# First layer: who makes the bf16 parts of K's second half

**Profile.** How to read it: one execution, slowest core, us unless ns; L and a number is a source line. 1 busy time by engine, 2 the same in 40 slices (tenths; PEclk the granted TensorE clock), 3 DMA queues, 4 the chain that set the end, 5 groups by cost and what they waited for, 6 DMA issues and landing times.

```text
span 523.4 us, 8961 instructions
## 1 busy us (share of the span) xinstructions
PE 429.0 (82%) x3584; PEld 311.1 (59%) x3584; DVE 354.1 (68%) x550; ACT 266.2 (51%) x571; POOL 105.0 (20%) x70
## 2 busy tenths in 40 slices
PE   0177687998787898475989998999789979999997
PEld 0124355665554485332854373444678869999996
DVE  4952977778486965499852838277464499777872
ACT  4314545775758344261313071455785066777762
POOL 4010000001057100073000408025300022333300
PEclk9999978999899599768899998999899989999999
DMA  5599333444230026200560000000930097640000
GB/s 212 141 288 321 122 91 88 113 122 123 70 89 1 1 59 275 51 0 0 209 276 0 2 0 2 0 0 6 360 119 3 0 328 259 218 162 1 2 2 20
DMA packets 27305, 54.11 MB, mean 103 GB/s; under 512 B 5017, under 2 KB 17529, under 8 KB 23930
## 3 DMA queue, kind: packets, MB, share of 16 engines
q1 hardware_dynamic: 27264, 53.54, 32.2%
HBM read 40.65 MB, written 0.26 MB: 78 GB/s over the span
## 4 chain that ended last, share of the span: by engine, by line
PE 55%; DVE 29%; ACT 6%; issue 6%; DMA 2%; POOL 1%; SPq 0%; DVEq 0%; ACTq 0%; POOLq 0%
PE ps L1218 17%; PE ps L1039 8%; DVE mx L1612 7%; PE ps L854 4%; PE ps L810 3%; PE ps L841 3%; DVE reg_b L1401 2%; DVE reg_a L1401 2%; PE ps L1183 2%; DVE reg_a L1313 2%; PE ps L949 1%; ACT reg_b L625 1%; PE ps L1173 1%; PE ps L1172 1%; PE ps L968 1%
## 5 line engine op out<-in xcount | busy, mean ns | idle before, releaser
L1612 DVE TENSOR_REDUCE mx<-ps 128x1 f32<-128x1024 f32 x64 | 76.8, 1221 | 44.3 <-PE ps L810 35.3
L625 ACT ACTIVATE reg_b<-ps 128x512 f32<-128x512 f32 x128 | 75.4, 598 | 46.8 <-PE ps L841 26.8
L841 PE MATMUL ps<-qreg,reg_b 98*128 98x128 bf16 x512 | 50.3, 236 | 4.9 <-ACT reg_b L625 3.7
L1039 PE MATMUL ps<-reg_b,xT 128*128 128x512 f32 x96 | 49.9, 644 | 0.0
L1218 PE MATMUL ps<-part_a 128*128 128x256 f32 x384 | 48.2, 283 | 0.4 <-DVE part_a L1757 0.4
L841 PEld LDWEIGHTS ps<-qreg,reg_b 98*128 98x128 bf16 x512 | 38.2, 106 | 15.8 <-ACT reg_b L625 6.7
L1218 PEld LDWEIGHTS ps<-part_a 128*128 128x128 f32 x384 | 46.9, 192 | 0.6 <-DVE part_a L1757 0.6
L854 PE MATMUL ps<-reg_b 128*32 128x128 f32 x1024 | 47.0, 305 | 0.0
L810 PE MATMUL ps<-reg_b,qreg 96*128 96x512 bf16 x96 | 37.1, 455 | 11.9 <-DVE mx L1612 9.2
L760 ACT ACTIVATE reg_a<-ps,b 128x256 f32<-128x256 f32 x64 | 30.2, 472 | 23.7 <-PE ps L1218 23.6
L1218 PE MATMUL ps<-part_a,part_b 128*128 128x256 f32 x288 | 37.5, 290 | 1.5 <-DVE part_a L1729 0.6
(11 more groups left out here) (278 smaller groups left out, 878.4 us busy)
## 6 DMA issues: line engine op xcount, KB each, us to landing
reg_b<-in_w SPq DMA_DIRECT2D x16, 512.0 KB, 7.6
reg_b<-in_w SPq DMA_DIRECT2D x8, 1024.0 KB, 6.9
reg_b<-reg_b SPq DMA_DIRECT2D x56, 128.0 KB, 2.8
reg_b<-in_w_qkv SPq DMA_DIRECT2D x3, 2048.0 KB, 13.4
reg_b<-reg_a SPq DMA_DIRECT2D x40, 128.0 KB, 2.5
reg_a<-in_ctxK SPq DMA_DIRECT2D x4, 1024.0 KB, 6.8
reg_a<-in_ctx SPq DMA_DIRECT2D x2, 2048.0 KB, 9.7
reg_a<-in_ctxT SPq DMA_DIRECT2D x2, 2048.0 KB, 10.0
```

The source lines that it names most:

```text
L625: sc.activation(pT[n % 3], score_b[n % 2], ACT.Exp).then_inc(S("exp_done"), 1)
L841: mm = pe.matmul(cols, kS[g % 3][0:SROWS, c // 8, j, P * (c % 8):P * (c % 8 + 1)], qT[b][0:SROWS, HPG * hg + j, :], start=not last, stop=True)
L1039: mm = pe.matmul(bank(b, n % 2), xT[b][:, i, :], w_qkv[:, j, i, 512 * n:512 * (n + 1)], start=False, stop=i == KD - 1)
L1612: ve.reduce_max(mx[:, piece // 2, piece % 2:piece % 2 + 1], score_a[m % 2].rearrange("p i k -> p (i k)"), X_AXIS).then_inc(S("max_done"), 1)
```

**Timings so far.**

| | before |
|---|---|
| time, median of 3 runs | 527.75 us (525.65 to 529.73) |
| the profiled execution: time, span | 525.38 us, 523.4 us |
| PE (TensorE matmul) busy | 429.0 us, 82% |
| DVE (VectorE) busy | 354.1 us, 68% |
| ACT (ScalarE) busy | 266.2 us, 51% |
| POOL (GpSimd) busy | 105.0 us, 20% |
| mean granted TensorE clock | 0.935 |
| DVE row maxima of all groups (`mx`, L1612) | 76.8 us, 64 of 1221 ns |
| chain of waits, by engine | PE 55%, DVE 29%, ACT 6%, issue 6% |

**Computes.**

```
scores = jnp.einsum('bhqd,bhkd->bhqk', qh, kh) / math.sqrt(hd)
scores = jnp.where(causal, scores, MASKED_BIAS)
attn = jax.nn.softmax(scores, axis=-1)
out = jnp.einsum('bhqk,bhkd->bhqd', attn, vh)
...
x = x + _L0_xattn_ref(_layernorm(x, axis=-1), ctx_2048, ctx_2048)
x = x + _L0_attn_ref(_layernorm(x, axis=-1), L0_attn_A_log, L0_attn_D, L0_attn_W_xproj)
```

**Patch.** For batch 1 alone, VectorE no longer makes any part of K, and the work goes head by head (four heads, 128x1024 elements each) rather than in two pairs (128x2048). ScalarE makes part 1 beside chunks 9, 11, 13 and 15 of group 0 (before: two casts beside chunks 10 and 14) and part 2 beside chunks 7, 9, 11 and 13 of group 1 (before: VectorE). GpSimd makes the first differences once group 1's `nm` is done, and the second ones once group 2's `nm` is done. The DMAs of batch 1 wait for as many parts as there now are.

```diff
@@ sync
-                    sp.wait_ge(S(f"k{part + 1}_done"), 2 * (b + 1))
+                    sp.wait_ge(S(f"k{part + 1}_done"), (2, 2 + HPG)[b])
@@ gpsimd
+            def late_residue(j):
+                pool.wait_ge(S("k1_done"), 2 + j + 1)
+                pool.tensor_tensor(ctxK[:, 1, j, :], ctxK[:, 1, j, :], ks3[1][0][:, j, :], ALU.subtract)\
+                    .then_inc(S("kres_done"), 1)
+
+            def late_part3(j):
+                pool.wait_ge(S("kres_done"), 2 + j + 1)
+                pool.wait_ge(S("k2_done"), 2 + j + 1)
+                pool.tensor_tensor(ks3[1][2][:, j, :], ctxK[:, 1, j, :], ks3[1][1][:, j, :], ALU.subtract)\
+                    .then_inc(S("k3_done"), 1)
...
                 pool.tensor_copy(va[g % 2][:, :, :, 0:HD0], src).then_inc(S("va_ready"), 1)
+                if g == 1:
+                    pool.wait_ge(S("nm_done"), 2)
+                    for j in range(HPG):
+                        late_residue(j)
+                if g == 2:
+                    pool.wait_ge(S("nm_done"), 3)
+                    for j in range(HPG):
+                        late_part3(j)
@@ scalar
             def key_part1(n):
...
-                if b == 1:
-                    sc.wait_ge(S("k3_done"), 2)
...
+            def late_part1(j):
+                sc.wait_ge(S("k3_done"), 2)
+                sc.wait_ge(S(f"ctxK_in{2 + j // 2}"), 16)
+                sc.copy(ks3[1][0][:, j, :], ctxK[:, 1, j, :]).then_inc(S("k1_done"), 1)
+
+            def late_part2(j):
+                sc.wait_ge(S("kres_done"), 2 + j + 1)
+                sc.copy(ks3[1][1][:, j, :], ctxK[:, 1, j, :]).then_inc(S("k2_done"), 1)
...
-            beside = {(0, 10): [(key_part1, 2)], (0, 14): [(key_part1, 3)], (3, 9): [(state_rates,)], ...
+            beside = {(0, 9): [(late_part1, 0)], (0, 11): [(late_part1, 1)], (0, 13): [(late_part1, 2)], (0, 15): [(late_part1, 3)],
+                      (1, 7): [(late_part2, 0)], (1, 9): [(late_part2, 1)], (1, 11): [(late_part2, 2)], (1, 13): [(late_part2, 3)],
+                      (3, 9): [(state_rates,)], ...
@@ vector
-            def key_part2(n):
-                b, pair = divmod(n, 2)
-                ve.wait_ge(S("kres_done"), n + 1)
-                ve.tensor_copy(ks3[b][1][:, 2 * pair:2 * pair + 2, :], ctxK[:, b, 2 * pair:2 * pair + 2, :])\
-                    .then_inc(S("k2_done"), 1)
...
-            beside = {(1, 4): [(key_residue, 2)], (1, 6): [(key_part2, 2)], (2, 0): [(key_part3, 2)],
-                      (2, 2): [(key_residue, 3)], (2, 4): [(key_part2, 3)], (2, 6): [(key_part3, 3)],
-                      (3, 8): [(masked_weight, 0)], ...
+            beside = {(3, 8): [(masked_weight, 0)], ...
```

More of the change, by code:

```diff
@@ L593, in state_rates @@
                 sc.activation(ea[:, :, :], a_log[:, :, :], ACT.Exp).then_inc(S("ea_done"), 1)
-            beside = {(0, 10): [(key_part1, 2)], (0, 14): [(key_part1, 3)], (3, 9): [(state_rates,)], (4, 1): [(weigh_masked, 0)], (4, 10): [(transposed_x, 1, 0)],
+            beside = {(0, 9): [(late_part1, 0)], (0, 11): [(late_part1, 1)], (0, 13): [(late_part1, 2)], (0, 15): [(late_part1, 3)],
+                      (1, 7): [(late_part2, 0)], (1, 9): [(late_part2, 1)], (1, 11): [(late_part2, 2)], (1, 13): [(late_part2, 3)],
+                      (3, 9): [(state_rates,)], (4, 1): [(weigh_masked, 0)], (4, 10): [(transposed_x, 1, 0)],
                       (4, 12): [(copy_z, 0)], (5, 0): [(softplus_exp, 0)], (5, 1): [(softplus_log, 0)], (6, 2): [(decay_exp, 0, 0)],
@@ L1593, in score_max @@
                                         ALU.mult, ALU.mult).then_inc(S("nb_done"), 1)
-            beside = {(1, 4): [(key_residue, 2)], (1, 6): [(key_part2, 2)], (2, 0): [(key_part3, 2)],
-                      (2, 2): [(key_residue, 3)], (2, 4): [(key_part2, 3)], (2, 6): [(key_part3, 3)],
-                      (3, 8): [(masked_weight, 0)], (5, 2): [(normalise, 0)], (5, 3): [(ln_stats, 1, 0)],
+            beside = {(3, 8): [(masked_weight, 0)], (5, 2): [(normalise, 0)], (5, 3): [(ln_stats, 1, 0)],
                       (5, 4): [(ln_apply, 1, 0)], (5, 8): [(step_magnitude, 0)], (6, 2): [(split_maps, 0)],
```

**Estimate beforehand.** VectorE was taken to set the pace in the two stages that the change touches. The gains 3.3 + 4.6 - 1.5 + 0.8 = 7.2 us, less some 0.5 us later, led to 521.0 us, range 517.5 to 526.5.

**Outcome.** The kernel now needs 1.6% less time.

| | before | after |
|---|---|---|
| time, median | 527.7 us (525.65 to 529.73) | 518.69 us (515.1 to 520.68) |
| the profiled execution: span | 523.4 us | 516.8 us |
| DVE busy | 354.1 us | 344.4 us |
| ACT busy | 266.2 us | 269.2 us |
| POOL busy | 105.0 us | 121.6 us |

The medians differ by 9.0 us. The ratio of the times is 0.9839 (95% interval 0.9803 to 0.9875), which is 8.5 us of the 527.7 us. The forecast was 521.0 us, range 517.5 to 526.5.

A forecast was written before the change was run, and what follows sets the result against it.

The forecast's parts named there:

- VectorE's pieces show nearly one to one: 3.3 us in stage 0: Stage 0, ahead of group 1's `nm`: 3.5 us leave VectorE's chain and about 3.3 us show as gain.
- Stage 1 without VectorE's 8.1 us would last 15.8 us, like the next one: Stage 1, ahead of group 2's `nm`: without VectorE's 8.1 us of pieces it lasts 15.8 us, a gain of 4.6 us.
- ScalarE's casts take 1.5 us back: Stage 1: four added ScalarE casts, each about half of 1.89 us, ahead of exponentials, cost 1.5 us.
- The clock gives 0.8 us back in stage 2: Stage 2 starts with a shorter wait and perhaps a better clock, gaining 0.8 us more.
- GpSimd takes 9.1 us for four subtractions and is just in time: Second four subtractions: near 80 to 89 us, last DMAs land near 92, TensorE wants group 4's keys near 93.
- The way to the other side, GpSimd twice as slow beside the maxima: K's third part ends near 98 us, group 4's scores start some 8 us late; time about 529 us.
- What follows moves earlier, less 0.5 us: After the first layer: everything moves earlier with the gain of the first stages, less some 0.5 us.

The follow-up runs named there:

- the second comparison: The changed kernel, unchanged, run once more and compared with the kernel before: 517.59 us, ratio 0.9873 (0.9816 to 0.993).

**Why the prediction was right, and where a step missed.**

The main cause of the measured gain (9.0 us between the medians, ratio 0.9839; 6.75 us, ratio 0.9873, when the changed kernel was run again) is that VectorE lost 3.5 us of work ahead of group 1's row maxima being done and 8.1 us ahead of group 2's. TensorE can't start a group's chunks before these maxima are done. The forecast had this mechanism, and its 521.0 us (6.7 us less) came close; that its sum met the first profile's to 0.1 us was luck, as two errors in it nearly cancelled. Two profiles of the changed kernel, the first one and that of the second comparison, show it stage by stage. Stage g goes from TensorE's start of group g's chunks to its start of the next group's:

| stage | before | forecast gain | gain, first profile | gain, second profile |
|---|---|---|---|---|
| 0 (maxima of group 1) | 23.69 us | 3.3 us | 4.0 us | 4.3 us |
| 1 (maxima of group 2) | 20.39 us | 4.6 - 1.5 = 3.1 us | 1.8 us | 4.4 us |
| 2 (maxima of group 3) | 15.79 us | 0.8 us | 1.4 us | 1.4 us |
| sum | | 7.2 us | 7.2 us | 10.0 us |

- **VectorE's pieces show nearly one to one: 3.3 us in stage 0.** Right, and a little small. From VectorE's first maximum in stage 0 to the next start of TensorE there were 14.07 us before and 10.25 us in both profiles of the changed kernel, 3.8 us less; 0.57 us of that is a wait of VectorE for scores that only the kernel before has, and without it the 3.3 us of the forecast are left. The rest of the 4.0 and 4.3 us comes from how soon the first scores were there: in the head of the stage eight 98x128 matmuls took 1.03 us, later 0.61 us, and this slow pace ended at another moment in each profile. With the pieces left out and made by nobody, stages 0 and 1 lasted 18.98 and 14.69 us, 4.7 and 5.7 us under the kernel before. With two subtractions of 2.28 us put back on VectorE alone, stage 0 went from 19.67 to 23.10 us (14.49 us instead of 10.25 from the first maximum on, so 4.24 us for 4.56 us of work), TensorE's wait for the maxima from 1.80 to 6.04 us, and the ratio to 0.994 (0.9894 to 0.9987), against 0.9839 (0.9803 to 0.9875) and 0.9873 (0.9816 to 0.993) without them.
- **Stage 1 without VectorE's 8.1 us would last 15.8 us, like the next one.** This step of the sum was wrong. The 15.79 us were themselves taken at a mean clock of 0.89; at full clock a stage without extra work is 14.4 to 14.7 us. So the term had to be 5.7 us ahead of what is given back, not 4.6 us.
- **ScalarE's casts take 1.5 us back.** Right: at full clock the stage lasts 15.99 us with the four casts and 14.63 us without them (one profile), 1.36 us; against the 14.69 us of the kernel with VectorE's pieces left out it is 1.30 us. A cast of half the size took 1.04 us, a little over half of the 1.89 us of a whole one.
- **The clock gives 0.8 us back in stage 2.** In stage 2 it was 1.4 us: TensorE enters that stage without a wait, the clock is 1.00 throughout, where the kernel before has 0.89 behind a wait of 2.45 us, and the stage is 14.43 us in every profile of the changed kernel. What the forecast left out is stage 1: the change leaves 1.80 us of the wait of 2.91 us ahead of it, and behind it the first profile has 6.17 us at 0.50 (4.53 us before the change). That execution lost 2.6 us by it: 18.62 us against the 15.99 us of another execution of the same kernel at clock 1.00. The forecast sum met the first profile's because this loss and the gains that were taken too small (0.7 us in stage 0, 1.1 in stage 1, 0.6 in stage 2) nearly cancelled. With the clock at 1.00 the same three stages gained 10.0 us.
- **GpSimd takes 9.1 us for four subtractions and is just in time.** 8.4 us, and in time. The forecast had GpSimd as the last in this chain. It was the DMA queue: the last subtraction ended (88.5 us) 2.8 us before the queue was through with the transfers of parts 1 and 2. The keys were nearly as tight as forecast: they landed near 94.3 us (estimated from the last issue and its 2.4 us to landing) and TensorE took them at 96.04 us, where the forecast had 92 and 93. Stage 1 lasted 14.63 us with GpSimd's subtractions and 14.69 us without them.
- **The way to the other side, GpSimd twice as slow beside the maxima.** It didn't come: 2.09 us for one of 128x1024, the maxima beside them took 1.22 or 1.23 us each, and the mean of all maxima was 1221 ns in both kernels. The Trainium skill ("SBUF — State Buffer", Who interferes with whom) says that on this chip a VectorE reduction never contends with GpSimd for the port that they share; the trace agrees in these 1.22 and 1.23 us.
- **What follows moves earlier, less 0.5 us.** Right in the first profile: the changed kernel was 7.1 us ahead after stage 2, 6.4 us at TensorE's start of the eighth group and 6.6 us at the end. Where the rest of the medians' 9.0 us comes from isn't known; whole times of one kernel spread over 5 us (515.1 to 520.68 us), and the clock in later stages differs between executions (stage 4 lasted 18.86 us at 0.91 in one profile of the changed kernel and 17.58 us at 1.00 in the other).

**What to carry to other kernels.**

Work that sits in an engine's queue ahead of the result on which the next stage waits is worth its full length there, however idle that engine is in the mean (VectorE was busy 68% of the span before the change). Look for an engine that has room in just that stretch, and price what it gives back by that engine's own waits: four casts of 1.04 us on ScalarE cost 1.36 us of the stage.
When one stage is taken as the measure of another, compare their granted clocks first; 15.79 us at 0.89 and 14.44 us at 1.00 were nearly the same work (TensorE had 227 and 228 matmuls). The granted clock isn't enough alone: it read 1.00 in the head of stage 0 while the matmuls ran at the slow pace, so look at the time of one matmul as well. And before a stage's length is put down to an edit, look whether its clock repeats in a second execution.

**What the runs showed of the hardware.**

- **The clock's fall in one and the same wait is not fixed by the program.** Over a wait of 1.80 us in an unchanged kernel the granted clock fell to 0.50 for 6.17 us in one execution, and stayed at 1.00 in another; in a kernel that differs only by an early fill of a buffer, so that its groups started 1.5 us later, it held 1.00 for 0.74 us behind a wait of 1.81 us and then fell (0.55 over the next 3.4 us). It stayed at 1.00 with 14 extra matmuls in the wait as well, and these, as the unchanged kernel can do without them, are not shown to hold it up. The Trainium skill ("TensorE: Matmul & The Clock Gate", What's actually happening) says that the gate's watch runs free and isn't reset when a kernel starts, so that the point of a change varies; the two executions are in keeping with it.
- **The granted clock of the profile can read 1.00 while matmuls run at the slow pace.** From 43.81 to 51.90 us in the changed kernel it read 1.00, and eight matmuls of 98x128 took 1.03 us; where it read 0.50, at 64.43 us, the same eight took 1.06 us, and at 52.27 us 0.61 us.
- **GpSimd can hold up VectorE's casts though not its maxima.** Three of the kernels in the experiments filled a buffer early on by GpSimd, and their groups started 1.5 to 2.5 us late. The timeline of POOL in the one with VectorE's pieces left out, which has two such fills:

```profile
22.43 1.88 POOL L390 MEMSET reg_a<- 128x2048 f32 x1 [13.55 <-DVE reg_b L1325]
24.26 3.10 POOL L391 MEMSET reg_b<- 128x2048 f32 x1
```

  and of DVE in it, over the same time:

```profile
22.61 3.00 DVE L1340 CAST oreg<-tmp 128x768 bf16<-128x768 f32 x1
25.64 0.50 DVE L1341 TENSOR_TENSOR tmpb<-tmp,oreg 128x256 f32<-128x256 f32 x1
26.18 2.04 DVE L1342 CAST oreg<-tmpb 128x512 bf16<-128x512 f32 x1
```

  In the kernel after, with no fill beside them, the same two casts take 1.44 and 1.01 us. The first cast ends 1.30 us behind the end of the first fill (24.31 us), a little less than its own length; the second fill ends 1.75 us behind that cast (25.61 us), and the second cast 0.86 us behind that fill (27.36 us). These are the times of two engines that take turns. The subtraction between the casts kept its 0.50 us. The same page on SBUF in the Trainium skill says that a cast of VectorE in its two-port mode and a GpSimd operation lock each other out for a whole instruction, and that a two-input VectorE operation isn't held by a GpSimd one that only writes; the rows agree with both, though no row says in which mode these casts ran.
- **GpSimd's f32 subtraction costs 1.8 times VectorE's by element:** 2.09 us for 128x1024 against 2.28 us for 128x2048, with an f32 or a bf16 result nearly alike (2.09 and 2.10 us). The Trainium skill ("GPSIMD Engine Reference", Elementwise — side-by-side cycle accounting) has 1.96 for an addition at 2048 elements; the measured 1.8, for a subtraction in pieces of 1024 and of 2048 elements, is somewhat less.
